# Filler matrix products on TensorE: eight in each of slots 7 to 14 of the last attention batch, 24 behind the last output tile

## The chip, the cores and the metric

One core of a Trainium2 chip runs the whole program. The metric is the device time of one execution in microseconds (us); the figure for a kernel is the median of its runs.

## The reference, cut to what matters

One transformer layer over 8 batches of 512 rows of width 512. Attention has 16 heads of 32; row i sees the 128 rows from i - 64 to i + 63. The feed-forward layer (hidden width 2048) works on integers that are rounded at run time: its inputs by one maximum over the whole tensor, its weights by one maximum per row.

```python
def xattn(query, key, value):                 # query = layernorm(x), key = value = ctx
    Q, K, V = proj(query, Wq, bq), proj(key, Wk, bk), proj(value, Wv, bv)   # 16 heads of 32
    scores = einsum('bhqd,bhkd->bhqk', Q, K) / sqrt(32)
    scores = where(band, scores, -1e9)        # band: -64 <= k - q < 64
    return einsum('bhqk,bhkd->bhqd', softmax(scores), V) @ Wo.T + bo
def quant_linear(x, w, b):
    xq = clip(round(x / s_in), 0, 255) * s_in        # s_in = max(x) / 255, one for the tensor
    wq = clip(round(w / s_w), -128, 127) * s_w       # s_w = max|w| / 127, one for each row
    return xq @ wq.T + round(b / (s_in * s_w)) * (s_in * s_w)
x = x + xattn(layernorm(x), ctx, ctx)
x = x + quant_linear(relu(quant_linear(layernorm(x), w1, b1)), w2, b2)
```

## The kernel before

Each engine has its own instruction list, written by hand and tied to the others by semaphores. Every engine works its list in order, so the order around the change is the order of the code.

**Attention.** The batches run one after the other, and each has 16 slots (`UN`); a slot is four heads (`HG`) by 128 query rows. In slot u TensorE does, in this order (`batch`, L803): in even slots up to 12 `scores` for slots u + 2 and u + 3 (16 products, L726); `turn_probs(u)` (four transposes of the probabilities, L737); the fill work of the slot (projections for this or the next batch, L646); `values(u)` (16 products, eight for each half of the window, L756). Around it run: ScalarE's copy `pT[:, 0]` of the transposed probabilities (L924), which VectorE's `first_side` (L1179) and GpSimd's `second_side` (L590) mask for the two halves of `values`; VectorE's `band` and `neg_max` (L1157 to L1170) on the next scores, ScalarE's exponentials of them (L914), and VectorE's `attn_low` (L1078). VectorE's list in a slot is: `band`, `attn_low` of the slot before, `first_side`, then other work.

**The last batch** has no next batch to project for: after slot 6 TensorE has no fill work until the first output tile O0 (`("O", 0)`) in slot 15. In its place the slots 7 to 14 prepare the weights w1 (`w1_tiles`, L155), two tiles in a slot: VectorE scales and rounds a tile to `w8` (L1196, waits for L936 of two tiles before), ScalarE widens it to `wb` (L936), TensorE transposes it (`turn_tile`, L768, behind `values`) into one of the PSUM banks 6 and 7 (`turning_bank`), and ScalarE places it in `w1T` (L941). In slots 6 to 13 VectorE also takes the row maxima of w1 (L1202), and at slots 14 and 15 those of w2 (L1210).

**Behind it** the output tiles O1 to O3 (L823, 12 products each) end the attention. Their last rows give a maximum over the whole tensor (L1144 to L1293 on VectorE, L633 on GpSimd), from which the inputs of the feed-forward layer are rounded (L1306), widened (L936), transposed (L834, `turn_tile`) and placed (L947). Then the first product runs (`first_product`, L836, 512 products of 128x512).

Of the kernel before, what the change touches and what calls it, by code (L numbers as in the profile page):

```python
# [31 lines left out]
P = 128  # L32
# [33 lines left out]
def build(nc, x, ctx_in, wq, bq, wk, bk, wv, bv, wo, bo, w1, b1, w2, b2, out):  # L66
# [3 lines left out]
    KT = D // P  # L70
# [28 lines left out]
    def main_uses(u, first, last):  # L99
        return ((fill_first if first else fill_back).get(u, []) + fill.get(u, [])  # L100
                + ([] if last else fill_next.get(u, [])))

    def small_uses(u, last):
        return [] if last else fill_small.get(u, [])

    def batch_uses(first=False, last=False):
        return [use for u in range(UN) for use in small_uses(u, last) + main_uses(u, first, last)]

    def is_back(u, use):
        return use in fill_back.get(u, [])  # L110

    def is_next(u, use):
        return use in fill_next.get(u, []) + fill_small.get(u, [])
# [7 lines left out]
    def count(uses, kinds):  # L121
        return len([use for use in uses if use[0][0] in kinds])

    def number(kinds, b, use, first=False, last=False):

        uses = batch_uses(first, last)
        i = count(uses[:uses.index(use)], kinds)
        if first:
            return count(before_loop, kinds) + i
        each = count(batch_uses(), kinds)  # L130
        return b * each + (count(before_loop, kinds) + count(batch_uses(first=True), kinds) - each + i)
# [8 lines left out]
    def ring_place(use, first=False, last=False):  # L140

        i = batch_uses(first, last).index(use)
        return i % RING if first else (FIRST - EACH + i) % RING
# [11 lines left out]
    w1_tiles = {7 + n: range(2 * n, 2 * n + 2) for n in range(FT // 2)}  # L155
    assert max(w1_tiles) < UN - 1

    with ExitStack() as stack:
        def sem(name):
            return stack.enter_context(nc.semaphore(name))  # L160


        start = (nc.sbuf_base + 31) // 32 * 32
# [25 lines left out]
        W, WT_at = {}, {}  # L189
# [105 lines left out]
        banks = stack.enter_context(nc.psum_tensor("banks", [P, 8, 512], F32))  # L295
# [7 lines left out]
        turning_bank = [banks[:, i, :] for i in (6, 7)]  # L303
# [56 lines left out]
        w1_int8, w1_bf16, w1_turned, w1_placed = (sem(f"w1_{n}") for n in ("int8", "bf16", "turned", "placed"))  # L360
# [278 lines left out]
        def _(pe):  # L639
# [15 lines left out]
            def cut(i, n=P):  # L655
                return slice(i * n, (i + 1) * n)

            def emptied(use, b, first=False, last=False):
                kinds, signal = (GROUPS, groups_done) if use[0] in GROUPS else (OTHERS, work_done)
                pe.wait_ge(signal, number(kinds, b, use, first, last) + 1)  # L660
# [6 lines left out]
            def work(use, bank, b, parity, seen):  # L667

                kind, i = use
                if kind[0] == "W":  # L670
                    if i == 0:
                        pe.wait_ge(w_in[kind[1]], 16)
                    for m in range(KT):
                        tr = pe.transpose(bank[:, cut(m)], w_nat[kind[1]][:, m, cut(i)], ident[:, :])
                    tr.then_inc(work_ready, 1)
                elif kind in "CX":
                    if kind == "X":
                        pe.wait_ge(x_normed, b * TT + (i + 1))
                    else:
                        pe.wait_ge(c_in, b * 16 + 16)  # L680
                    for k in range(KT):
                        src = c_nat[:, i, cut(k)] if kind == "C" else x_nat[:, i, cut(k)]
                        tr = pe.transpose(bank[:, cut(k)], src, ident[:, :])  # L683
                    tr.then_inc(work_ready, 1)
                elif kind in "KQ":
                    src = cT if kind == "K" else xT
                    if i == 0:
                        seen([("C" if kind == "K" else "X", TT - 1), ("W" + kind.lower(), KT - 1)])
                    three(bank, lambda k: pair(W[kind.lower()], every, k, cut(i)),
                          lambda k: pair(src, every, k, every), range(KT), work_ready)  # L690
                elif kind in "Vv":
                    seen([("C", i), ("Wv", KT - 1)])
                    three(bank, lambda k: pair(cT, every, k, cut(i)),
                          lambda k: pair(W["v"], every, k, every), range(KT), work_ready)
                else:

                    pe.wait_ge(attn_lo, b * UN + (UN - TT + i + 1))
                    three(bank, lambda c: pair(aT, every, c, cut(i)),
                          lambda c: pair(W["o"], every, c, every), range(KT), work_ready)
# [30 lines left out]
            def turn_probs(b, u):  # L730

                pe.wait_ge(probs_ready, b * UN + (u + 1))
                if not (isinstance(b, int) and b == 0 and u == 0):

                    pe.wait_ge(pT_first, b * UN + u)
                for h in range(HG):
                    tr = pe.transpose(turn_bank[:, cut(h)], probs[:, u % 4, h, :], ident[:, :])  # L737
                tr.then_inc(turned_ready, 1)
# [21 lines left out]
            def turn_tile(src, bank_pair, number, widened, turned, placed, parity=None):  # L760

                parity = number % 2 if parity is None else parity
                bank = bank_pair[parity].bitcast(BF16)
                pe.wait_ge(widened, number + 1)
                if not (isinstance(number, int) and number < 2):
                    pe.wait_ge(placed, number - 1)
                for k in range(4):
                    tr = pe.transpose(bank[:, cut(k)], src[:, parity, cut(k)], ident_b[:, :])  # L768
                tr.then_inc(turned, 1)

            def seen_before(uses):
                pe.wait_ge(work_done, max(count(before_loop[:before_loop.index(v)], OTHERS) for v in uses) + 1)

            pe.wait_ge(ident_ready, 1)
            for n, use in enumerate(before_loop):
                if n >= 4:
                    emptied_early(n - 4)
                work(use, early_bank[n % 4], 0, 0, seen_before)
                if use == ("Q", 0):
                    scores(0, 0)  # L780
# [3 lines left out]
            def batch(b, parity, first, last):  # L784
                mine = batch_uses(first, last)

                def seen(uses):
                    pe.wait_ge(work_done, number(OTHERS, b, uses[0], first, last) + 1)

                def fill_work(u, use):  # L790
                    if last and use == ("O", 0):

                        pe.wait_ge(w1_placed, FT)
                    i = mine.index(use)
                    if i >= RING:
                        emptied(mine[i - RING], b, first, last)
                    elif not first:
                        emptied(batch_uses()[i - RING], b - 1)
                    shift = -1 if is_back(u, use) else 1 if is_next(u, use) else 0
                    work(use, work_bank[ring_place(use, first, last)], b + shift,  # L800
                         (parity + shift) % 2, (lambda uses: None) if use[0] == "v" else seen)

                for u in range(UN):  # L803
                    if u % 2 == 0:
                        if u + 2 < UN:
                            scores(b, u // 2 + 1)
                        elif not last:
                            scores(b + 1, 0)
                    turn_probs(b, u)
                    for use in small_uses(u, last) + main_uses(u, first, last):  # L810
                        fill_work(u, use)
                    values(b, u, parity)
                    if last:
                        for n in w1_tiles.get(u, ()):
                            if n == 0:
                                emptied(("Q", KT - 1), b, first, last)
                            turn_tile(wb, turning_bank, n, w1_bf16, w1_turned, w1_placed)

            batch(0, 0, True, False)
            for b in range(1, B - 1):  # L820
                batch(b, b % 2, False, False)
# [7 lines left out]

            pe.wait_ge(work_done, LAST_DONE)
            for t in range(TT):
                turn_tile(xqb, turning_bank, t, x_bf16, x_turned, x_placed)  # L834
# [28 lines left out]
            for k in range(B):  # L863
# [4 lines left out]
                for f in range(FT):  # L868
                    pe.wait_ge(hq_ready, k * FT + (f + 1))
                    for t in range(TT):  # L870
                        mm = pe.matmul(sum_bank(k, t), hq[:, (k * FT + f) % HQ, cut(t)], w2T[:, f, :],  # L871
                                       start=(f == 0), stop=(f == FT - 1))
# [579 lines left out]
```

## Time and profile before

| | |
|---|---|
| time, median of 3 runs | 974.47 us (973.95 to 975.85) |
| profiled execution | 972.89 us, its span 971.2 us |
| PE busy | 874.9 us (90%) |
| DVE / ACT / POOL busy | 740.0 (76%) / 556.8 (57%) / 430.8 us (44%) |
| chain that ended last, by engine | PE 57%, issue 22%, DVE 14%, ACT 6% |
| mean granted TensorE clock | 0.954 of full |

PE is TensorE's product queue, DVE is VectorE, ACT ScalarE, POOL GpSimd. PEclk is the granted TensorE clock: 1.00 is 2.4 GHz, 0.50 is 1.2 GHz. A row of the timeline gives start, duration, engine, line, operation, output and inputs, shape and number of instructions merged in the row; a bracket at its end is the idle time of the engine just before it, with what ended it. The duration of a row of products reaches to the modelled end of the last one, and the next row can begin before that.

### The profile page before, as it was taken

The page shows a single profiled execution, that of the slowest core. Times are in us where ns is not written, and L with a number is a line of the kernel's source. Part 1 is how long each engine was busy: PE and PEld are TensorE (multiplying, and loading weights), DVE is VectorE, ACT ScalarE, POOL GpSimd, SP SyncE. Part 2 cuts the span into 40 slices and gives each one's busy share as a digit, 9 for nine tenths or more (in the row PEclk, how much of TensorE's full clock was granted, in tenths as well). Part 3 has the DMA queues.
Part 4 walks back from the last instruction along what each step waited for, and adds up shares of the span by engine and source line. Part 5 has one row for each costly group of instructions (what it writes and reads, how often), then busy time and mean ns, then how long its engine had stood idle before and what let it go on. Part 6 is the DMA issues. An engine that isn't in the chain of part 4 may idle for free.

```text
span 971.2 us, 19341 instructions
## 1 busy us (share of the span) xinstructions
PE 874.9 (90%) x6700; PEld 586.8 (60%) x6724; DVE 740.0 (76%) x2238; ACT 556.8 (57%) x1697; POOL 430.8 (44%) x499
## 2 busy tenths in 40 slices
PE   2798999999999999999999999855668999889996
PEld 2575777777777777777777777633434444334442
DVE  3356767868777877878877876778767888799997
ACT  2345665666565665665665665556178333279983
POOL 2325875874875785776676686434200000000000
PEclk9898999999999999999999999956779999999999
DMA  9300020120220220220211220170345676759973
GB/s 293 118 2 1 2 88 34 55 88 24 67 87 23 66 88 23 67 88 23 66 60 41 66 99 12 37 299 2 94 135 178 234 253 215 252 163 368 350 269 103
DMA packets 48464, 110.05 MB, mean 113 GB/s; under 512 B 7536, under 2 KB 7536, under 8 KB 47856
## 3 DMA queue, kind: packets, MB, share of 16 engines
q1 hardware_dynamic: 48368, 108.82, 32.7%
q8 instruction: 54, 0.88, 0.4%
q14 instruction: 42, 0.34, 0.1%
HBM read 73.67 MB, written 35.13 MB: 112 GB/s over the span
## 4 chain that ended last, share of the span: by engine, by line
PE 57%; issue 22%; DVE 14%; ACT 6%; POOL 0%; POOLq 0%; ACTq 0%; DVEq 0%
PE banks L646 26%; PE banks L871 11%; PE banks L726 6%; PE banks L737 6%; PE banks L756 5%; PE banks L683 3%; ACT probs L914 2%; DVE pT L1179 2%; DVE neg_max L1170 2%; DVE banks L1157 2%; DVE res_stats L1144 1%; ACT q_group L903 1%; DVE stats L1099 1%; DVE banks L1165 1%; ACT wb L936 1%
## 5 line engine op out<-in xcount | busy, mean ns | idle before, releaser
L590 POOL TENSOR_TENSOR pT<-pT,sides_T 128x512 f32<-128x512 f32 x128 | 165.6, 1294 | 155.5 <-ACT pT L924 153.9
L914 ACT ACTIVATE probs<-banks,neg_max 128x128 f32<-128x128 f32 x512 | 181.7, 372 | 33.7 <-DVE neg_max L1170 31.3
L599 POOL TENSOR_TENSOR probs<-probs,recip 128x512 f32<-128x512 f32 x128 | 133.0, 1048 | 75.1 <-DVE recip L1175 74.5
L1157 DVE COPY_PREDICATED banks<-below,banks 128x256 f32<-128x256 int32 x256 | 96.6, 423 | 83.0 <-issue 80.6
L924 ACT COPY pT<-banks 128x512 f32<-128x512 f32 x128 | 75.2, 587 | 126.5 <-PE banks L737 126.5
L871 PE MATMUL banks<-w2T,hq 128*128 128x512 bf16 x502 | 113.4, 386 | 7.4 <-DVE hq L1393 6.8
L843 PE MATMUL banks<-xqT,w1T 128*128 128x512 bf16 x498 | 117.5, 383 | 1.8 <-ACT xqT L947 1.1
L756 PE MATMUL banks<-pT,v 128*32 128x128 f32 x2048 | 86.2, 286 | 23.9 <-DVE pT L1179 23.9
L914 ACT ACTIVATION_READ_ACCUMULATOR probs<-banks,neg_max 128x1 f32 x512 | 107.6, 210 | 0.0
L1170 DVE TENSOR_REDUCE neg_max<-banks 128x2 f32<-128x256 f32 x256 | 95.8, 417 | 0.0
L871 PEld LDWEIGHTS banks<-w2T,hq 128*128 128x128 bf16 x512 | 50.4, 99 | 70.1 <-issue 7.8
L756 PEld LDWEIGHTS banks<-pT,v 128*32 128x32 f32 x2048 | 49.2, 111 | 70.9 <-issue 49.5
L1179 DVE TENSOR_TENSOR pT<-banks,sides_T 128x512 f32<-128x512 f32 x128 | 87.4, 682 | 6.0 <-ACT pT L924 5.2
L737 PE MATMUL banks<-ident,probs 128*128 128x128 f32 x512 | 87.6, 296 | 0.0
L726 PE MATMUL banks<-k_group,q_group 32*128 32x256 f32 x1024 | 77.1, 417 | 5.9 <-ACT q_group L903 3.9
L843 PEld LDWEIGHTS banks<-xqT,w1T 128*128 128x128 bf16 x512 | 48.2, 99 | 52.0 <-ACT xqT L947 2.5
L737 PEld LDWEIGHTS banks<-ident,probs 128*128 128x128 f32 x512 | 56.5, 146 | 34.5 <-issue 31.0
L879 ACT ACTIVATE aT_hi<-banks 128x128 fp32r<-128x128 f32 x128 | 35.5, 278 | 69.6 <-PE banks L756 69.6
L1334 DVE CUSTOM_DVE_ANT_0 ring<-banks,zero 128x512 f32<-128x512 f32 x80 | 55.2, 691 | 16.7 <-PE banks L843 16.4
L635 POOL PARTITION_ALL_REDUCE sc<-sc x1 | 0.3, 350 | 138.3 <-DVE sc L1372 138.3
L726 PEld LDWEIGHTS banks<-k_group,q_group 32*128 32x128 f32 x1024 | 48.2, 192 | 22.0 <-issue 9.5
L646 PE MATMUL banks<-cT_hi,WkT_hi 128*128 128x512 f32 x128 | 53.5, 418 | 5.1 <-DVE cT_lo L1078 5.1
(157 smaller groups left out, 1913.0 us busy)
## 6 DMA issues: line engine op xcount, KB each, us to landing
h_groups<-ring SPq DMA_DIRECT2D x14, 768.0 KB, 3.8
c_nat<-in_ctx SPq DMA_DIRECT2D x8, 1024.0 KB, 7.3
x_rows<-res SPq DMA_DIRECT2D x32, 256.0 KB, 2.0
x_in<-x_rows SPq DMA_DIRECT2D x32, 256.0 KB, 4.0
x_res<-x_rows SPq DMA_DIRECT2D x32, 256.0 KB, 4.7
h_groups<-ring SPq DMA_DIRECT2D x14, 512.0 KB, 2.9
x_nat<-in_x SPq DMA_DIRECT2D x8, 768.0 KB, 5.0
res<-in_x SPq DMA_DIRECT2D x24, 256.0 KB, 3.2
```

Source lines behind the costliest of these rows:

```text
L590: pool.tensor_tensor(pT[:, 2, :].rearrange("p (h q) -> p h q", h=HG), pT[:, 0, :].rearrange("p (h q) -> p h q", h=HG), sides_T[:, 1, :].un ...
L599: pool.tensor_tensor(probs[:, r, :, :], probs[:, r, :, :], recip[:, r, :].unsqueeze(2).to_broadcast([P, HG, P]), ALU.mult).then_inc(probs_ ...
L646: mm = pe.matmul(bank, a, c, start=(n == 0), stop=(n == 3 * len(steps) - 1))
L726: mm = pe.matmul(o, q_group[rows, c % 2, cut(j + n)], k, start=True, stop=True, tile_position=(h * DK, 0))
L737: tr = pe.transpose(turn_bank[:, cut(h)], probs[:, u % 4, h, :], ident[:, :])
L756: mm = pe.matmul(value_bank[h * DK:(h + 1) * DK, :], vN[:, parity, t, first:first + DK], pT[:, 1 + i, cut(h)], start=(i == 0), stop=(i == ...
L843: mm = pe.matmul(banks[:, f % 4, :], w1T[:, k, cut(f)], xqT[:, k, cut(n % 2, S)], start=(k == 0), stop=(k == KT - 1))
L871: mm = pe.matmul(sum_bank(k, t), hq[:, (k * FT + f) % HQ, cut(t)], w2T[:, f, :], start=(f == 0), stop=(f == FT - 1))
L914: last = act.activation(probs[:, r, h, :], score_bank[h][:, n * 2 * P:n * 2 * P + P], ACT.Exp, scale=-1.0, bias=neg_max[:, r, h:h + 1], ac ...
L1157: last = dve.copy_predicated(four[:, :, 0, :], below[:, :].bitcast(I32).unsqueeze(1).to_broadcast([P, 2, P]), four[:, :, 1, :])
L1170: dve.tensor_reduce(neg_max[:, r:r + 2, h], four[:, :, 0, :], AX.X, ALU.min).then_inc(max_ready, 1)
L1179: dve.tensor_tensor(pT[:, 1, :].rearrange("p (h q) -> p h q", h=HG), turn_bank.rearrange("p (h q) -> p h q", h=HG), sides_T[:, 0, :].unsqu ...
```

## The change

A helper `idle_products(n, bank)` issues n products of a 128x128 part of `Wo`'s high half with a 128x512 part of it. Nothing reads their result. Eight go to bank 6 in each of the slots 7 to 14 of the last batch, between `turn_probs` and `values`, behind a wait that the last tile held in bank 6 has been placed (in slot 7: that Q3 has been taken from it). 24 go to bank 0 behind the products of O3, before the wait that leads to the transposes of the rounded inputs.

```diff
+            def idle_products(n, bank):
+
+                for _ in range(n):
+                    pe.matmul(bank, W["o"][0][:, 0, 0:P], W["o"][0][:, 1, 0:bank.shape[-1]], start=True, stop=True)
...
                     turn_probs(b, u)
+                    if last and u in w1_tiles:
+
+                        n = w1_tiles[u][0]
+                        if n == 0:
+                            emptied(("Q", KT - 1), b, first, last)
+                        else:
+                            pe.wait_ge(w1_placed, n - 1)
+                        idle_products(8, turning_bank[0])
                     for use in small_uses(u, last) + main_uses(u, first, last):
                         fill_work(u, use)
                     values(b, u, parity)
...
+            idle_products(24, banks[:, 0, :])
             pe.wait_ge(work_done, LAST_DONE)
             for t in range(TT):
                 turn_tile(xqb, turning_bank, t, x_bf16, x_turned, x_placed)
```

TensorE's list in slot 8 of the last batch (L737 `turn_probs`, L774 the fillers, L756 `values`):

```order
 L737 MATMUL banks<-ident,probs 128x128 [waits pT_first,probs_ready]
 L737 MATMUL banks<-ident,probs 128x128 x3
+L774 MATMUL banks<-WoT_hi 128x512 [waits w1_placed]
+L774 MATMUL banks<-WoT_hi 128x512 x7
 L756 MATMUL banks<-pT,v 32x128 [waits pT_first,attn_lo]
 L756 MATMUL banks<-pT,v 32x128 x3
```

The eight products stand ahead of the wait of `values`, with a wait of their own on a semaphore that ScalarE raises at L941; nothing else of the slot has moved.

TensorE's list at the end of attention (L646 the last products of O3, L768 the transposes of the rounded inputs):

```order
 L646 MATMUL banks<-WoT_lo,aT_hi 128x512
 L646 MATMUL banks<-WoT_hi,aT_lo 128x512
+L774 MATMUL banks<-WoT_hi 128x512 x24
 L768 MATMUL banks<-ident_b,xqb 128x128 [waits x_bf16,work_done]
 L768 MATMUL banks<-ident_b,xqb 128x128 x3
```

The 24 products wait for nothing and stand ahead of the wait for the first rounded inputs.

## Rows read from the trace of the kernel before

**Rows 1.** Busy time and granted clock (third number from the end) by stretch.
```profile
29.50:36.00 6.50, 3.87 (x29) 2.83 (x27) 4.97 (x8) 4.51 (x9) 4.17 (x5) 1.00 0.02 3
612.00:628.00 16.00, 15.21 (x139) 11.01 (x140) 11.13 (x38) 9.70 (x41) 8.35 (x8) 1.00 0.07 25
633.60:654.00 20.40, 12.97 (x100) 7.51 (x100) 14.44 (x36) 10.63 (x33) 7.09 (x6) 0.50 0.84 328
657.50:688.00 30.50, 18.06 (x144) 11.39 (x143) 25.57 (x55) 18.26 (x53) 14.58 (x12) 0.56 0.00 1
```
**Rows 2.** Timeline of PE, slots 6 and 7 of the last batch, clock full.
```profile
623.44 1.15 PE L726 MATMUL banks<-k_group,q_group 32*128 32x256 f32 x16 [0.20 <-ACT q_group L903]
624.52 0.65 PE L737 MATMUL banks<-ident,probs 128*128 128x128 f32 x4
624.93 0.48 PE L646 MATMUL banks<-xT_hi,WqT_hi 128*128 128x512 f32 x1
...
627.54 0.39 PE L646 MATMUL banks<-xT_hi,WqT_lo 128*128 128x512 f32 x1
627.86 0.64 PE L756 MATMUL banks<-pT,v 128*32 128x128 f32 x16
...
632.88 0.64 PE L756 MATMUL banks<-pT,v 128*32 128x128 f32 x16 [3.79 <-DVE pT L1179]
```
**Rows 3.** Timeline of PE, slots 9 and 10, clock half until 654.
```profile
644.33 1.06 PE L737 MATMUL banks<-ident,probs 128*128 128x128 f32 x4
646.94 1.18 PE L756 MATMUL banks<-pT,v 128*32 128x128 f32 x16 [1.55 <-DVE pT L1179]
...
650.03 0.61 PE L768 MATMUL banks<-ident_b,wb 128*128 128x128 bf16 x4 [0.40 <-ACT wb L936]
650.57 2.09 PE L726 MATMUL banks<-k_group,q_group 32*128 32x256 f32 x16
...
655.83 0.64 PE L756 MATMUL banks<-pT,v 128*32 128x128 f32 x16 [2.12 <-DVE pT L1179]
```
**Rows 4.** Timeline of DVE: where slots 8 to 11 and 14 left it idle.
```profile
638.42 0.06 DVE L1070 MEMSET spare<- 128x1 f32 x1 [1.97 <-PE banks L726]
...
646.10 0.69 DVE L1179 TENSOR_TENSOR pT<-banks,sides_T 128x512 f32<-128x512 f32 x1 [0.93 <-ACT pT L924]
...
652.83 0.06 DVE L1070 MEMSET spare<- 128x1 f32 x1 [2.05 <-PE banks L726]
...
660.55 0.69 DVE L1179 TENSOR_TENSOR pT<-banks,sides_T 128x512 f32<-128x512 f32 x1 [0.25 <-ACT pT L924]
...
681.06 0.69 DVE L1179 TENSOR_TENSOR pT<-banks,sides_T 128x512 f32<-128x512 f32 x1 [0.45 <-ACT pT L924]
```
**Rows 5.** Timeline of PE, the first and the fifth product of O0.
```profile
686.27 0.79 PE L646 MATMUL banks<-WoT_hi,aT_hi 128*128 128x512 f32 x1
...
688.14 0.41 PE L646 MATMUL banks<-WoT_lo,aT_hi 128*128 128x512 f32 x1
```
**Rows 6.** Timeline of POOL, the second mask of slot 9.
```profile
646.15 1.26 POOL L590 TENSOR_TENSOR pT<-pT,sides_T 128x512 f32<-128x512 f32 x1 [4.83 <-ACT pT L924]
```
**Rows 7.** Timeline of PE, gaps in the first projections of the program.
```profile
31.00 1.85 PE L683 MATMUL banks<-ident,x_nat 128*128 128x128 f32 x12
33.97 0.63 PE L683 MATMUL banks<-ident,x_nat 128*128 128x128 f32 x4 [1.13 <-DVE xT_lo L1078]
36.10 0.64 PE L646 MATMUL banks<-xT_hi,WqT_hi 128*128 128x512 f32 x1 [1.50 <-DVE xT_lo L1078]
...
46.55 0.47 PE L646 MATMUL banks<-WvT_hi,cT_hi 128*128 128x512 f32 x1 [1.99 <-DVE WvT_lo L1078]
```
**Rows 8.** Timeline of PE behind the attention: transposes of the inputs, first products.
```profile
707.57 1.04 PE L768 MATMUL banks<-ident_b,xqb 128*128 128x128 bf16 x8 [8.42 <-ACT xqb L936]
...
712.04 3.19 PE L843 MATMUL banks<-xqT,w1T 128*128 128x512 bf16 x7 [1.08 <-ACT xqT L947]
...
716.84 0.40 PE L768 MATMUL banks<-ident_b,xqb 128*128 128x128 bf16 x4 [0.33 <-ACT xqb L936]
```

## The prediction

> **What bounds it now.** I read the granted clock by stretch first, then TensorE's timeline in the last batch, then VectorE's, for what follows a faster TensorE. As long as the last batch has projections, TensorE is busy 15.21 of 16 us at the full clock; from 633.6 us to 654 it has the half clock, and from 657.5 to 688 a mean of 0.56 [rows 1]. The fall follows an idle time of 3.79 us that ends only when VectorE's mask of slot 7 is there [rows 2]. In this stage TensorE is idle for over a third of the time, yet its work is on the path: nearly every step waits for the one before it, on another engine. In slot 9 `values` waits 1.55 us for VectorE's mask; in slot 10 VectorE waits 2.05 us for TensorE's scores [rows 3, 4]. So a product that takes twice as long delays the chain, and the reader is to see that at one place the chain is VectorE's own and a faster TensorE gives nothing.
>
> **What the clock is worth.** The same steps at both levels [rows 2, 3, 8]: scores 2.09 against 1.15 us, 0.94 less; `turn_probs` 1.06 against 0.65, 0.41 less; `values` 1.18 against 0.64, 0.54 less; a w1 tile 0.61 against 0.40, 0.21 less (only the second tile of a slot is on the path; the first runs beside ScalarE's placing of another). What a slot saves ends where VectorE has no idle time left, so each sum is cut at the idle time of VectorE there [rows 4]:
> - into slot 8: tile and scores 1.15, room 1.97: 1.15 us.
> - into 9: `values`, tile, `turn_probs` 1.16, room 0.93: 0.93.
> - into 10: `values`, tile, scores 1.69, room 2.05: 1.69. Into 12 the same again: 1.69.
> - into 11: `values` was at full speed already (0.64 [rows 3]); tile and `turn_probs` 0.62, room 0.25: 0.25.
> - into 13: VectorE went from slot 12's mask to slot 13's with no idle time: 0.
> - into 14: 1.16, room 0.45: 0.45.
> - from 14 to the first product of O0, which waits for ScalarE's last placing and not for VectorE: `values` and tile, 0.75.
> - O0's first four steps took 1.87 us [rows 5]; at the full clock eleven steps took 2.61, so four take 0.95 [rows 2]: 0.92.
>
> Together 7.83 us if the clock never falls. What follows O0 (`values` of slot 15, 36 products of O1 to O3, VectorE's chain to the rounding) starts earlier by as much and has the clock that it had.
>
> **What the fillers cost.** They have the shape of the projections' products, so the twelve of slot 6 price them: from the first of these to `values` 2.93 us, less four steps of 0.237 makes 1.98 for eight; the first starts 0.41 behind the start of `turn_probs` [rows 2]. So `values` can start 2.39 us behind `turn_probs`. Without fillers its first half would start 2.61 - 0.41 = 2.20 behind it in slot 9 (646.94 less 644.33, at a `turn_probs` of full speed), its second half when GpSimd's mask is there, 646.15 + 1.26 - 644.33 - 0.41 = 2.67 [rows 3, 6]. The first half needs about 0.32, so the second is late by 2.39 + 0.32 - 2.67 = 0.04 us. In even slots VectorE's work on the scores makes the wait longer still. In slots 9, 11 and 14 I take 0.1 us each: 0.3 in all, and 7.5 us are left. That cover is gone where the clock is half: below. The fillers' own wait, on ScalarE's L941, costs nothing: in TensorE's list the tile of that copy is followed by `turn_probs`, and ScalarE does the copy ahead of the one that `values` needs anyway. Slot 7's is on Q3, which ScalarE takes before slot 7. No DMA and no other queue moves. In slot 7 `values` waits for VectorE until 632.88 with or without fillers; they fill 1.98 of the 3.79 us [rows 2].
>
> **Does the clock stay?** This is the unknown. The longest gap, slot 7's, falls from 3.79 to about 1.8 us; others are 1 to 2 us. A gap of 1.99 us between dense work left the clock at full; gaps of 1.13 and 1.50 with 0.63 of transposes between them ended in the half clock by 36.10 (the stretch to 36.00 is at 1.00) [rows 1, 7]. So single gaps of this length are safe and two with little between are not; slots with both are there, above all where VectorE's work on w1 spaces the tiles. Bounds for a slot in which it falls: below, 0.94 of gain lost (7.5 over 8 slots) if the rise comes inside the block; above, 0.94 and a late `values`. At half speed a step is 1.87 / 4 = 0.47 [rows 5], the block 3.7, and `values` starts some 1.06 + 3.7 = 4.8 us behind `turn_probs` instead of 2.61: 2.1 late, 3.0 in all. The run before the rise at 654 was the 2.09 us of scores and the transposes behind them, 3.1 us together without a gap [rows 1, 3]; one block with its `turn_probs` is longer (4.8), so I take 1.3, near the lower bound, and two such slots: 2.6. **Term: -4.9 us**, between -7.8 and, with six slots fallen, +0.3.
>
> One rule of the Trainium skill speaks against the change. The Trainium skill ("TensorE: Matmul & The Clock Gate", Part 4, PE-mode transpose) says that transposes do not count as work for the clock gate in the way that products do. By that rule `turn_probs` and the w1 tiles would not hold the clock, five slots would fall, and the sum would be the second rival's. This trace speaks against it: from 29.5 to 36 us the clock stood at 1.00 with transposes alone on TensorE [rows 1, 7].
>
> **The 24 behind O3.** 24 steps of 0.237 are 5.7 of the 8.42 us for which TensorE is idle ahead of the first transposes of the inputs [rows 8]; VectorE's chain sets that time, so they cost nothing: **0**. About 2.7 us of gap stay, then transposes with gaps, then 1.08 before the products. With two shorter gaps the clock fell [rows 7], so I expect it back at half before the first products. Bounds: nothing, or, if it holds, seven products in 7 x 0.237 = 1.66 instead of 3.19 us and one transpose at 0.40 for 0.61: -1.7.
>
> **Sum.** 972.89 - 4.9 = 968.0 us for an execution like the profiled one. That one lies 1.58 under the median of the runs; nothing in the rows says that the runs lack this stage, so the forecast for the median is 974.47 - 4.9 = **969.6 us**.
>
> **The rivals.**
> - *The full clock reaches the first products too*: the gap left behind the 24 fillers is shorter than slot 7's 3.79. Against it the two short gaps that brought a fall. 969.6 - 1.7 = 967.9 us.
> - *The clock falls again in most slots*: only scores, fillers and `values` hold it. Five slots at 1.3 take 6.5 of the 7.5: 974.47 - 1.0 = 973.5 us. For it: the two-gap fall. Against: the transposes above.
> - *Slower: the fillers run at half speed and hold up `values`*: if a block does not bring the clock up, seven slots (8 to 14) start `values` 2.1 us later, less about 2 us that VectorE's own chain hides: some 12 us, 986.5. It decides from three such slots on (3 x 3.0 is over 7.5). For it: slot 8's scores and transposes, as long as slot 10's, were followed by no rise before 654. Against: with eight products behind them the run is longer by half and more.
> - *Nothing happens*, since the fillers could be stuck behind L941's wait until `values` is due: the order of ScalarE's list speaks against it. I count it with the second rival.
>
> **How the numbers follow.** Forecast 0.66, clock also at the first products 0.11, falls again in most slots 0.18, fillers at half speed 0.05. The range goes from 966.3 (7.8 gained, and a little at the first products) to 973.3; outside are the slower case and the upper part of the third. 0.2% is 1.9 us, about what the measurement can tell from no change. Faster by more: the first two and a quarter of the third, 0.82. Within it: most of the rest of the third, 0.12. Slower: the fourth and 0.01 of the third, 0.06.
>
> **What would show it.** Right: clock mostly 1.00 from 633 to 690; scores at 1.15, `values` at 0.64; fillers 0.24 us apart, `values` waiting for GpSimd or VectorE and not starting at the last filler's end; O0's first product near 681; no idle time of VectorE ahead of the masks of slots 11, 13, 14. Wrong: a clock of 0.50 through whole slots with `values` right behind the fillers; or a full clock with O0 no earlier, which would mean that VectorE's chain bounds more slots than I counted. For the 24: the clock at 712 us less the shift.

## The result, and the profile after

| | before | changed |
|---|---|---|
| median, 20 runs each, measured together | 978.04 us (973.95 to 979.21) | 973.14 us (968.03 to 975.82) |
| ratio, 95% interval | 1 | 0.9955 (0.9942 to 0.9968): 4.4 us less |
| profiled execution | 972.89 us, span 971.2 | 968.03 us, span 966.3 |
| mean granted clock | 0.954 | 0.976 |

The change is faster, by 4.4 us by the ratio and by 4.9 us between the medians; 4.9 us was forecast. The level was missed: the forecast stood at 969.6 us, the median is 973.14, since the kernel before lies at 978.04 over 20 runs and not at the 974.47 of the first three. Counted from 978.04, the forecast time would have been a gain of 8.4 us, nearly twice the one that came.

Busy time and granted clock (third number from the end) by stretch, of the changed kernel:

```profile
612.00:628.00 16.00, 15.21 (x148) 10.91 (x146) 11.08 (x40) 10.09 (x41) 7.98 (x8) 1.00 0.05 17
633.60:654.00 20.40, 16.17 (x122) 11.30 (x123) 15.74 (x40) 11.77 (x38) 7.93 (x7) 0.76 0.84 328
657.50:688.00 30.50, 23.92 (x203) 16.83 (x202) 26.44 (x52) 17.40 (x52) 16.47 (x13) 0.94 0.01 2
688.00:704.00 16.00, 12.56 (x60) 9.86 (x59) 12.57 (x54) 1.95 (x4) 0.38 (x1) 1.00 0.60 161
704.90:711.60 6.70, 5.56 (x19) 2.41 (x20) 2.76 (x10) 4.86 (x9) 0.00 (x0) 0.50 0.40 119
```

The clock of the slots went from 0.50 and 0.56 [rows 1] to 0.76 and 0.94: it still falls, but it comes back each time. The timeline of PE shows both, in slots 7 to 10 and at O0 (L774 are the fillers):

```profile
628.49 2.08 PE L774 MATMUL banks<-WoT_hi 128*128 128x512 f32 x8
632.51 0.64 PE L756 MATMUL banks<-pT,v 128*32 128x128 f32 x16 [1.94 <-DVE pT L1193]
634.17 0.58 PE L768 MATMUL banks<-ident_b,wb 128*128 128x128 bf16 x4 [1.02 <-ACT wb L950]
...
638.59 2.73 PE L774 MATMUL banks<-WoT_hi 128*128 128x512 f32 x8
641.25 0.64 PE L756 MATMUL banks<-pT,v 128*32 128x128 f32 x16
...
644.04 0.61 PE L737 MATMUL banks<-ident,probs 128*128 128x128 f32 x4
644.40 2.09 PE L774 MATMUL banks<-WoT_hi 128*128 128x512 f32 x8
646.42 0.75 PE L756 MATMUL banks<-pT,v 128*32 128x128 f32 x16
...
649.54 1.51 PE L726 MATMUL banks<-k_group,q_group 32*128 32x256 f32 x16
...
682.32 0.50 PE L646 MATMUL banks<-WoT_hi,aT_hi 128*128 128x512 f32 x1 [0.23 <-ACT w1T L955]
```

Slot 7's idle time fell from 3.79 us [rows 2] to 1.94. `values` behind it still ran at full speed (0.64); the clock went to half behind the next gap, of 1.02 us, where a tile that takes 0.40 at the full clock took 0.58. Slot 8's block, at half speed at its start, took 2.73 us: the rise came inside it. In slot 9 `values` starts 2.38 us behind `turn_probs` (646.42 less 644.04), and its two halves stretch over 0.75 us, as the second waits for GpSimd, whose mask ends at 646.69. The scores of slot 10 fall back to half speed halfway (1.51). O0 starts at 682.32 instead of 686.27 [rows 5].

Where VectorE is idle ahead of a step that waits for TensorE (timeline of DVE):

```profile
638.06 0.06 DVE L1084 MEMSET spare<- 128x1 f32 x1 [1.98 <-PE banks L726]
...
645.36 0.69 DVE L1193 TENSOR_TENSOR pT<-banks,sides_T 128x512 f32<-128x512 f32 x1 [0.51 <-ACT pT L938]
...
651.20 0.06 DVE L1084 MEMSET spare<- 128x1 f32 x1 [1.16 <-PE banks L726]
...
664.32 0.06 DVE L1084 MEMSET spare<- 128x1 f32 x1 [0.90 <-PE banks L726]
```

The 0.93 and 2.05 us of slots 9 and 10 [rows 4] are 0.51 and 1.16. Slot 12's wait is 0.90; in the kernel before it was 2.05 as well:

```profile
667.27 0.43 DVE L1157 COPY_PREDICATED banks<-below,banks 128x256 f32<-128x256 int32 x1 [2.05 <-PE banks L726]
```

Slot 8's 1.97 is unchanged at 1.98, as the clock had fallen ahead of it. The waits ahead of the masks of slots 11 and 14 are gone. The end of the attention in the changed kernel (timeline of PE):

```profile
694.18 5.60 PE L774 MATMUL banks<-WoT_hi 128*128 128x512 f32 x24
702.78 0.83 PE L768 MATMUL banks<-ident_b,xqb 128*128 128x128 bf16 x8 [3.00 <-ACT xqb L950]
...
706.65 3.60 PE L857 MATMUL banks<-xqT,w1T 128*128 128x512 bf16 x8 [0.68 <-ACT xqT L961]
```

The 24 fill 5.6 us, 3.00 stay idle, the first transposes still run at the full clock (0.83 for eight instead of 1.04 [rows 8]), and the first products are at half again.

### The profile page after: what moved, and what is told of

The parts are those of the page before. It is cut to its first block, busy times and chain, and to the rows that moved or that the text cites. A ratio compares the mean times of both kernels' runs of the same rounds, so it can differ in the third digit from the quotient of the medians.

```text
span 966.3 us, 19541 instructions
## 1 busy us (share of the span) xinstructions
PE 888.2 (92%) x6812; PEld 598.7 (62%) x6812; DVE 739.8 (77%) x2238; ACT 558.5 (58%) x1697; POOL 430.8 (45%) x499
## 4 chain that ended last, share of the span: by engine, by line
PE 57%; issue 22%; DVE 15%; ACT 6%; POOL 0%; POOLq 0%; ACTq 0%; DVEq 0%
PE banks L646 26%; PE banks L885 10%; PE banks L737 6%; PE banks L726 6%; PE banks L756 5%; PE banks L683 3%; ACT probs L928 3%; DVE neg_max L1184 2%; DVE pT L1193 2%; DVE banks L1171 2%; DVE res_stats L1158 1%; ACT q_group L917 1%; PE banks L774 1%; DVE stats L1113 1%; DVE banks L1179 1%
## 5 line engine op out<-in xcount | busy, mean ns | idle before, releaser
L857 PE MATMUL banks<-xqT,w1T 128*128 128x512 bf16 x512 | 120.1, 384 | 0.7 <-ACT xqT L961 0.7
L756 PE MATMUL banks<-pT,v 128*32 128x128 f32 x2048 | 83.8, 281 | 10.1 <-DVE pT L1193 10.0
L737 PE MATMUL banks<-ident,probs 128*128 128x128 f32 x512 | 85.6, 291 | 0.0
L756 PEld LDWEIGHTS banks<-pT,v 128*32 128x32 f32 x2048 | 48.5, 109 | 56.4 <-issue 46.3
L737 PEld LDWEIGHTS banks<-ident,probs 128*128 128x128 f32 x512 | 54.8, 143 | 34.3 <-issue 30.7
L646 PE MATMUL banks<-cT_hi,WkT_hi 128*128 128x512 f32 x128 | 53.6, 419 | 5.1 <-DVE cT_lo L1092 5.1
```

What stands on the lines that cost most here:

```text
L646: mm = pe.matmul(bank, a, c, start=(n == 0), stop=(n == 3 * len(steps) - 1))
L756: mm = pe.matmul(value_bank[h * DK:(h + 1) * DK, :], vN[:, parity, t, first:first + DK], pT[:, 1 + i, cut(h)], start=(i == 0), stop=(i == ...
L857: mm = pe.matmul(banks[:, f % 4, :], w1T[:, k, cut(f)], xqT[:, k, cut(n % 2, S)], start=(k == 0), stop=(k == KT - 1))
```

## The experiments

All times are against the kernel before, run beside them. The trace gives each kernel's stages, worked out from the first product of each: slot 7's `turn_probs`, O0, the first product of the feed-forward layer, and the span's end.

| kernel | start to slot 7 | slot 7 to O0 | O0 to first product | to the end | slot 7 to the end |
|---|---|---|---|---|---|
| before | 628.43 | 57.84 | 25.77 | 259.16 | 342.77 |
| before, second trace | 630.57 | 57.91 | 26.05 | 259.57 | 343.53 |
| the 24 alone | 633.49 | 58.42 | 25.45 | 259.14 | 343.01 |
| changed | 628.08 | 54.24 | 24.33 | 259.65 | 338.22 |
| changed, second trace | 632.43 | 53.74 | 24.52 | 259.91 | 338.17 |
| slots' fillers alone | 632.84 | 53.74 | 24.92 | 259.60 | 338.26 |
| 16, 8, 3 and 2 in the slots | 633.57 | 51.02 | 24.94 | 259.47 | 335.43 |
| sixteen in each slot | 628.75 | 62.40 | 24.73 | 259.12 | 346.25 |
| transposes as fillers | 629.10 | 55.97 | 24.32 | 259.71 | 340.00 |
| fillers at the start alone | 630.42 | 57.96 | 26.09 | 259.53 | 343.58 |
| slots and start | 631.14 | 51.01 | 24.31 | 259.54 | 334.86 |
| slots, start and tail | 630.52 | 51.02 | 24.10 | 257.86 | 332.98 |

**The fillers of the slots alone.**

```diff
-            idle_products(24, banks[:, 0, :])
```

> The eight fillers in slots 7 to 14 without the 24 behind O3. Theory (the slots' fillers hold the clock up for TensorE's steps that are on the path; the 24 neither cost nor gain): the same as the changed kernel, 4.4 to 4.9 us under the kernel before, first products at half clock at their start. Rival (the 24 bring a part of the gain by a higher clock at the rounded inputs' transposes and the first products): 1.5 us or more of the gain goes, 3 us under the kernel before or less.

Measured: 973.12 us, ratio 0.9948 (0.9933 to 0.9962), 5.1 us less. From slot 7 to the end it takes 338.26 us, like the changed kernel's 338.22 and 338.17. The whole gain is the slots', as far as the two intervals can tell.

**The 24 alone**: the change without its part in the slots.

> The 24 products behind O3 alone. Theory: no difference from the kernel before, within 1 us either way; clock 1.00 until some us behind the fillers, 0.50 when the first products start. Rival: 1.5 us or more faster, with the first products at full clock.

Measured: 978.09 us, ratio 0.9994 (0.9980 to 1.0008). The granted clock behind the fillers, and at the first products (717.36 us):

```profile
704.50:712.00 7.50, 5.59 (x25) 4.31 (x23) 5.95 (x30) 0.00 (x0) 0.38 (x1) 1.00 0.64 167
714.00:721.00 7.00, 4.86 (x20) 2.44 (x22) 3.49 (x15) 5.16 (x10) 0.00 (x0) 0.51 0.50 175
```

The clock is held to 712 us and is at half (0.51) in the stretch of the products that could have used it.

**More fillers in the gaps that were left.**

```diff
-                        idle_products(8, turning_bank[0])
+                        idle_products(16 if n == 0 else 8, turning_bank[0])
...
                         for n in w1_tiles.get(u, ()):
...
+                            if n % 2 == 0:
+                                idle_products(3, turning_bank[0])
+                            elif n > 1:
+                                pe.wait_ge(w1_placed, n - 1)
+                                idle_products(2, turning_bank[1])
                             turn_tile(wb, turning_bank, n, w1_bf16, w1_turned, w1_placed)
```

> The change, with more fillers where TensorE still idles: 16 instead of 8 in slot 7, three behind values ahead of each slot's first tile, two between its two tiles. Theory (about 2.6 us of the 7.5 are still lost to the stretches of half clock that the changed kernel has left, in slots 8, 10 and 12): clock 1.00 from 628 us to the end of O3, scores at 1.15 us in all slots, 7 us under the kernel before. Rival (VectorE's chain bounds what is left, so a clock that never falls is worth nothing more): the clock is full and the time that of the changed kernel, 4.4 to 4.9 us under. Second rival (the added fillers hold up the tiles): slower than the changed kernel.

Measured: 969.90 us, ratio 0.9915 (0.9901 to 0.9928), 8.3 us less. The clock from slot 7 to O1, and then VectorE's waits in slots 8 to 10:

```profile
634.00:689.00 55.00, 51.45 (x417) 33.84 (x415) 47.75 (x115) 34.56 (x106) 26.38 (x21) 1.00 0.37 140
```
```profile
642.39 0.06 DVE L1089 MEMSET spare<- 128x1 f32 x1 [0.82 <-PE banks L726]
...
648.90 0.69 DVE L1198 TENSOR_TENSOR pT<-banks,sides_T 128x512 f32<-128x512 f32 x1 [0.18 <-ACT pT L943]
...
654.39 0.06 DVE L1089 MEMSET spare<- 128x1 f32 x1 [0.82 <-PE banks L726]
```

The clock never falls, and slot 7 to the end takes 335.43 us, 7.3 less than in the first trace of before and 8.1 less than in the second; the 7.5 us that a held clock was said to be worth lies between. The rival, that VectorE had nothing more to give, is out: its waits for scores shrank to 0.82 us. So is the second, that the added products hold up the tiles.

**Sixteen in each slot.**

```diff
-                        idle_products(8, turning_bank[0])
+                        idle_products(16, turning_bank[0])
```

> Sixteen instead of eight fillers in each of slots 7 to 14, all else as in the changed kernel. Theory (eight fit into the wait of values, more do not): values starts 0.41 + 16 x 0.237 = 4.2 us behind turn_probs instead of 2.4 to 2.7, 1.5 us late in seven slots, some 8 us after what VectorE covers, less 2 us for a clock that no longer falls: 1 to 3 us over the kernel before, values at the last filler's end. Rival (VectorE bounds these slots, TensorE has room): 4 us or more under the kernel before.

Measured: 979.25 us, ratio 1.0015 (1.0001 to 1.0029), 1.5 us more, just clear of no change. From slot 7 to the end its trace takes 346.25 us, 2.7 to 3.5 more than the traces of before. Slot 9, timeline of PE:

```profile
645.92 0.61 PE L737 MATMUL banks<-ident,probs 128*128 128x128 f32 x4
646.28 3.92 PE L774 MATMUL banks<-WoT_hi 128*128 128x512 f32 x16
650.13 0.64 PE L756 MATMUL banks<-pT,v 128*32 128x128 f32 x16
```

`values` starts 4.21 us behind `turn_probs`, right behind the last filler, and runs through both halves in 0.64 us because both masks are there by 648.58. The fillers' room is the wait that they fill; the clock, at 1.00 from 641 to 690 us, can't pay for more.

**Transposes as fillers.**

```diff
-                        idle_products(8, turning_bank[0])
+                        for i in range(16):
+                            pe.transpose(turning_bank[0][:, cut(i % 4)], ident[:, :], ident[:, :])
```

> The changed kernel with 16 transposes of the identity (four in 0.66 us at the full clock, so about 2 us a slot) in place of the eight products of each slot. Theory (transposes hold the clock as products do): clock as in the changed kernel, 4 to 5 us under the kernel before. Rival, by the rule of the Trainium skill that transposes do not count for the clock: the clock stays at 0.50 through the slots, the 16 take about 3.5 us there, and the time is that of the kernel before or up to 12 us more.

Measured: 973.14 us, ratio 0.9957 (0.9937 to 0.9976), the changed kernel's time. Granted clock from slot 8 to O1, and the blocks of slots 9 and 14 (timeline):

```profile
633.00:690.00 57.00, 42.08 (x418) 32.04 (x419) 46.06 (x103) 33.12 (x103) 24.90 (x20) 0.88 0.33 125
```
```profile
644.86 1.91 PE L823 MATMUL banks<-ident 128*128 128x128 f32 x16
646.70 0.84 PE L756 MATMUL banks<-pT,v 128*32 128x128 f32 x16
...
677.58 0.61 PE L768 MATMUL banks<-ident_b,wb 128*128 128x128 bf16 x4 [0.78 <-ACT wb L951]
677.98 1.06 PE L737 MATMUL banks<-ident,probs 128*128 128x128 f32 x4
678.84 2.68 PE L823 MATMUL banks<-ident 128*128 128x128 f32 x16
681.45 0.64 PE L756 MATMUL banks<-pT,v 128*32 128x128 f32 x16
```

Transposes of f32 bring the clock up: in slot 14 nothing but transposes runs from 677.58 us on, at half speed first, and `values` behind them is at full speed. The Trainium skill ("TensorE: Matmul & The Clock Gate", Part 4: PE-mode transpose) says that transposes don't count as busy for the clock in the same way; that does not hold for these. Whether they are as good as products is open. The medians agree, but in this one trace the clock fell in slots 8, 10, 12 and 14, and slot 7 to O0 took 55.97 us, 1.7 to 2.2 more than with products.

**A second trace of each kernel**, one run each, to see what differs between executions.

> The kernel before once more, for a second trace. Theory (an execution's level comes from the clock ahead of slot 7, not from slots 7 to 15): slot 7 starts near 628.4 or near 633 us, and from slot 7 to the first product of O0 it is 57.8 us within 1, as in the first trace. Rival: the start is as in the first trace, and the difference lies in the last batch.

> The changed kernel once more, for a second trace. Theory: as above for the start; from slot 7 to O0 54.2 us within 1.5, since the clock falls at other slots in each execution. Rival: the gain in the slots is the same 3.6 us in every execution.

Measured: slot 7 at 630.57 and at 632.43 us; from slot 7 to O0 57.91 and 53.74 us. From slot 7 to the end, 343.53 and 338.17 against 342.77 and 338.22. From slot 7 on an execution of the same kernel takes the same time within 0.8 us, and the gain is 4.6 to 5.4. What comes ahead of slot 7 does not take the same time, though it is the same code in all kernels without fillers at the start: slot 7 starts anywhere from 628.08 to 633.57 us. That it would be one of two levels was wrong; 630.57 is neither.

**Fillers at the start**, where the trace of the 24 alone loses its time. That trace has the same two gaps, 1.99 and 2.04 us, as the first trace of before, where the steps behind them ran at full speed: 0.47 us behind the first [rows 7] and 1.15 behind the second,

```profile
61.48 1.15 PE L726 MATMUL banks<-k_group,q_group 32*128 32x256 f32 x16 [2.04 <-DVE WoT_lo L1078]
```

In the trace of the 24 alone (timeline of PE):

```profile
48.27 0.65 PE L646 MATMUL banks<-WvT_hi,cT_hi 128*128 128x512 f32 x1 [1.99 <-DVE WvT_lo L1084]
...
64.81 1.51 PE L726 MATMUL banks<-k_group,q_group 32*128 32x256 f32 x16 [2.04 <-DVE WoT_lo L1084]
```

Here the clock behind them is at half:

```profile
48.60:51.80 3.20, 3.20 (x9) 2.46 (x9) 0.00 (x0) 0.00 (x0) 0.00 (x0) 0.50 0.00 0
...
65.60:68.50 2.90, 2.90 (x16) 1.97 (x9) 1.90 (x6) 1.10 (x5) 0.44 (x1) 0.50 0.02 6
```

All nine traces without fillers at the start have these two gaps, and they fall into two groups. In five the clock from 46 to 52 us is 1.00, and slot 7 starts between 628.08 and 630.57 us; in four (the 24 alone, the second trace of the changed kernel, the slots' fillers alone, and 16, 8, 3 and 2) it is 0.72 to 0.76, and slot 7 starts between 632.43 and 633.57. From the step behind the first gap to the step behind the second it takes 14.9 us in the five and 16.5 in the four. Both traces of the kernel before are among the five.

The experiment fills the two gaps in the kernel before; `start_products` issues products like those of `idle_products`, of Wk's high half in place of Wo's:

```diff
+                if use == ("V", 0):
+                    start_products(8, early_bank[n % 4])
                 work(use, early_bank[n % 4], 0, 0, seen_before)
...
+            emptied_early(len(before_loop) - 4)
+            start_products(8, early_bank[len(before_loop) % 4])
             pe.wait_ge(work_done, BEFORE_OTHERS)
```

> The kernel before, without the change, with eight filler products in each of two waits at the program's start: ahead of the first V projection (idle 1.99 us) and behind the transposes of Wo (idle 2.04 us). Theory (the level of 974 or 978 us of an execution is set there: the clock falls behind these two gaps in some executions and not in others): the slow level goes, the runs lie near 974, 3 to 4 us under the kernel before in the median, with a smaller spread; clock 1.00 from 46 to 70 us. Rival (the level comes from when the first loads arrive, and the clock only follows): no change, runs from 974 to 979 as before.

Measured: 975.90 us (973.13 to 976.97), ratio 0.9976 (0.9964 to 0.9988), 2.3 us less; the kernel before ran from 973.97 to 981.22 beside it. The runs at 978 are gone, but not all of the 3 to 4 us came. Its stretches:

```profile
46.00:70.00 24.00, 23.76 (x140) 19.00 (x139) 13.68 (x37) 9.05 (x33) 3.33 (x3) 1.00 0.00 1
77.00:84.00 7.00, 4.72 (x52) 3.02 (x52) 3.62 (x12) 3.61 (x18) 3.27 (x4) 0.53 0.01 2
84.10:86.40 2.30, 2.30 (x15) 1.67 (x8) 1.65 (x7) 0.65 (x2) 0.20 (x1) 0.50 0.00 0
```

The clock holds over the two gaps now; a third, near 77 us, still ends in the half clock, and that half clock lasts past 86.4 us in this trace. Slot 7 starts between 630.42 and 631.14 us in the three kernels with these fillers.

**Slots and start together.**

> Both: the fillers of the kernel with 16, 8, 3 and 2 in the last batch (8 us under the kernel before) and those at the start. Theory: the two gains add up, 11 to 12 us under the kernel before. Rival (the start's fillers are worth nothing): 8 us under.

Measured: 967.29 us (966.0 to 968.6), ratio 0.9891 (0.9872 to 0.9910), 10.7 us less. The 8.3 and the 2.3 add up.

**And the tail.**

```diff
-            idle_products(24, banks[:, 0, :])
+            tail_products(36)
             pe.wait_ge(work_done, LAST_DONE)
             for t in range(TT):
+                if t >= 2:
+                    tail_products(2)
                 turn_tile(xqb, turning_bank, t, x_bf16, x_turned, x_placed)
+            tail_products(3)
```

`tail_products` issues products of a part of `w1T` with another.

> As the kernel with the fillers in the last batch and at the start, and behind O3 36 products in place of 24, two ahead of the third and the fourth transposed tile of the rounded inputs and three ahead of the first product of the feed-forward layer (of w1 by w1, since Wo is overwritten there). Theory (24 gave nothing because the clock fell in the 3 us gap behind them and the shorter ones after it): the clock is 1.00 through to the first products, seven of them in 1.7 instead of 3.2 us, 1.5 to 2 us under the kernel with the start's fillers. Rival (the transposes and ScalarE's copies bound that place): the clock is full and the time the same. Second rival: the added products hold up the transposes, 1 us over.

Measured: 965.13 us (964.8 to 965.5), ratio 0.9868 (0.9848 to 0.9888), 12.9 us less and 2.2 less than without the tail. The clock stays up from O2 to the first products, and the first eight of these take 1.90 us (timeline), where the changed kernel needed 3.60:

```profile
690.00:710.00 20.00, 18.23 (x98) 9.27 (x97) 14.15 (x59) 8.18 (x15) 0.38 (x1) 1.00 0.63 180
```
```profile
705.64 1.90 PE L879 MATMUL banks<-xqT,w1T 128*128 128x512 bf16 x8
```

From slot 7 to the end the traces differ by 1.9 us. This version beats both kernels. Its six runs lie within 0.7 us of each other.

## Why the prediction was right or wrong

**The step that failed is the level in the sum**: "nothing in the rows says that the runs lack this stage, so the forecast for the median is 974.47 - 4.9 = 969.6 us". Three runs and one trace were taken for the kernel's level. Over 20 runs it is 978.04, and 13 of the 20 lie above 977: the three were low by luck. The trace that the argument rests on is an early one: in it slot 7 starts at 628.43 us, in others of the same code up to 633.57. The trace of the 24 alone, an execution of 978.44 us whose fillers change nothing, shows where a usual execution loses its time: its span is 5.3 us longer, and 5.06 of them lie ahead of slot 7 (633.49 less 628.43). The forecast carried 974.47 over as the level of all runs, 3.57 us too low. Most of the spread ahead of slot 7 arises in the first 90 us, in part at the two gaps behind which the clock falls in some executions and not in others; the fillers at the start show that part, 2.3 us in the median. What decides the rest (the end of the half clock that begins near 77 us, a first projection of TensorE that starts anywhere from 22.86 to 24.42 us in the nine traces) was not tried. That the two profiled executions differ by just the forecast 4.9 us (972.89 and 968.03) is luck in part: both had the full clock at the start.

**A reading in the same place was wrong with it**: "single gaps of this length are safe". The 1.99 us gap left the clock at full in five of the nine traces and was followed by the half clock in four. Nor do two gaps with little between, which the prediction held unsafe, always end in it: in the trace with transposes as fillers, gaps of 1.49 and 1.50 us with 0.63 between them left the clock at 1.00 (36 to 46 us). What decides between the two outcomes, no run here shows.

**The term of the slots held**, though the level did not. -4.9 us was forecast; the traces give 342.77, 343.53 and 343.01 us from slot 7 to the end without the slots' fillers, and 338.22, 338.17 and 338.26 with them: 4.9 between the means. "Two such slots" at 1.3 us, 2.6 together, were to fall. In the second trace and with the slots' fillers alone the clock fell in two, slots 8 and 10, and slot 7 to O0 took 2.7 us more than with the clock held (53.74 and 51.02); in the first trace it fell in three, slots 8, 10 and 12, and took 3.2 more. The ceiling of 7.5 us was tested by itself and measured 7.3 to 8.1.

**The cost of the fillers held**: `values` 2.39 us behind `turn_probs`, measured 2.38; with sixteen 4.2, measured 4.21. The sign that `values` would not start at the last filler's end was not met in slot 9: it starts there, 0.37 us behind VectorE's mask (ready at 646.05), and only the wait of its second half for GpSimd keeps that nearly free. **The 24 at nothing held** as well: 0.9994.

**The rivals.** The full clock did not reach the first products with 24 fillers; with 36 and some more in the gaps it does, and gives 2.2 us where 1.7 was said. The slower case did not come, since a block of eight brings the clock up from half: slot 8's took 2.73 us and not 3.7. A small part of it did: in slots 8, 10 and 12 `values` starts at the end of a slowed block, 0.3 to 0.7 us behind the later of its two masks. That the clock falls again in most slots did not come either.

## What to carry to other kernels

Where TensorE works in short steps between waits for other engines and its own steps are on the path, useless products in the wait can be worth the difference between the two clocks, as long as the block is no longer than the wait: eight gave some 5 us here, sixteen cost 1.5. Fill every gap on the way to the work that is to profit, or none: 24 products that left gaps behind them gave nothing, 43 that left almost none gave 2.2 us. And before a forecast in fractions of a per cent, know how far the executions of the kernel before lie apart: one trace and three runs were 3.6 us off.

## What the runs showed of the hardware

A gap of 1.99 us between the same two pieces of work left the granted clock at 1.00 in five executions and was followed by 0.50 in four. The Trainium skill ("TensorE: Matmul & The Clock Gate", Why this matters for your kernels) warns of idle gaps between bursts of products; here the gap of 1.99 us, shorter than the page's, was enough in the four. The same code ahead of slot 7 took 628.08 to 633.57 us in nine traces. With the gaps filled at the start, in the slots and at the tail, six runs lay within 0.7 us, where 23 of the kernel before spread over 7.25 us.
